# Second expert matmul with the weights stationary: outputs made transposed, copied out by ScalarE, turned back by TensorE

## The chip, the cores and the metric

The kernel runs on one core of a Trainium2 chip. The metric is device microseconds (us) of one launch, the median of several runs, lower is better. One extra execution is recorded by the hardware profiler; its trace gives the rows below. Engine names in the rows: PE is TensorE's matmul and PEld its load of the stationary operand, DVE is VectorE, ACT is ScalarE, POOL is GpSimd, SP is SyncE.

## The reference

Sixteen sequences of 224 tokens (512 wide) pass a sigmoid cross-attention over 750 context rows, and then a layer of eight experts, each token going to one of them. Only the experts matter here:

```python
h = _gelu(jnp.einsum('ecd,edf->ecf', buf, W1) + b1[:, None, :])
expert_out = jnp.einsum('ecf,efd->ecd', h, W2) + b2[:, None, :]
gathered = expert_out[routes, jnp.minimum(pos_tok, capacity - 1)]
final = jnp.where(keep[:, None], gathered, xs)
```

`e` runs over 8 experts, `c` over at most 448 slots of an expert, `d` over the width 512, `f` over 2048 hidden units. The expert matmuls are float32 made of three products of two-part operands (a rounded high part and the rest).

## The kernel before

The program first runs the attention for the 16 sequences, with the router of each, and then the experts one after another. All of the change lies in the experts.

An expert has 448 slots in four tiles of 112. How many of them hold tokens is known only on the chip: TensorE reads the count (`value_load`, L1348) and takes one of three arms of code, for one tile, for up to three, or for four (L1349 to L1355). The hidden units are cut into 8 chunks of 256, each of two halves `f` of 128.

For each chunk TensorE runs two steps. `hidden(e, c)` makes the hidden units of a chunk: for each half 12 matmuls (4 pieces of the width, 3 products), weights stationary, slots streaming (L1307), into one bank of `ps_four`. ScalarE applies gelu to it (L678), VectorE cuts it into high part and rest (`split_hidden`, L989 and L991). `outputs(e, c)` multiplies the hidden units with the second weights: for each half and each tile of 112 slots three matmuls with the 112 slots stationary and 512 output columns streaming (L1322), summed over all 16 halves in the tile's bank of `ps_scores` (`ps_y`). Rows of the trace thus show 24 matmuls for a `hidden` and 6, 18 or 24 for an `outputs` of one, three or four tiles. The order on TensorE is hidden of chunk c+1, then outputs of chunk c.

At the end of an expert (L1337 to L1344) TensorE makes the last hidden chunk, half of the outputs of the one before, the 16 transposes that turn the next expert's slots (`turn_slots`, L1291), the other half of these outputs, the next expert's hidden chunk 0, and the outputs of the last chunk. Then the loop over the experts jumps back, the next count is read, and the arm for it is entered at its hidden chunk 1.

The sums are taken from PSUM by VectorE in `results(e)` (L993): four instructions, one a tile, which add the residual `res_b` and write `y_sb`; they wait for `y_chunk` (the last outputs of the expert). In VectorE's order they stand in the next expert's chunk 0, behind its two `split_hidden` and ahead of the rest of the second weights' chunk 1 and the first weights' chunk 2 (L1002 to L1012). Each signals `y_ready`, for which the next expert's first outputs wait (L1320) and GpSimd, which scatters the rows to memory (`store`, L516).

ScalarE and VectorE also cut every chunk of both weights in two parts (`split_w1`, `split_w2`, L656 to L667 and L971 to L977), chunk by chunk, released by TensorE's progress. All queues are in program order; what ties them are the semaphores named in the code.

## Time and profile before

| | |
|---|---|
| runs | 1758.45, 1751.92, 1758.20 us (median 1758.2) |
| profiled execution | 1753.33 us, of which the span from first to last instruction is 1751.6 |
| TensorE busy (matmul) | 1666.6 us, 95% of the span |
| VectorE, ScalarE busy | 765.6 us (44%), 757.8 us (43%) |
| mean granted TensorE clock | 0.97 of full speed |
| the experts | from about 1184.9 us to the end |

The profile's chain that ended last is 90% TensorE; the outputs at L1322 hold 13% of the span in it, the hidden matmuls at L1307 another 13%. Matmuls overlap in the records, so the time that one takes in a row of them is read from the chain's pieces (24 matmuls in so many us) and not from the mean of single records.

### The profile page before, as it was taken

The page shows a single profiled execution, that of the slowest core. Times are in us where ns is not written, and L with a number is a line of the kernel's source. Part 1 is how long each engine was busy: PE and PEld are TensorE (multiplying, and loading weights), DVE is VectorE, ACT ScalarE, POOL GpSimd, SP SyncE. Part 2 cuts the span into 40 slices and gives each one's busy share as a digit, 9 for nine tenths or more (in the row PEclk, how much of TensorE's full clock was granted, in tenths as well). Part 3 has the DMA queues.
Part 4 walks back from the last instruction along what each step waited for, and adds up shares of the span by engine and source line. Part 5 has one row for each costly group of instructions (what it writes and reads, how often), then busy time and mean ns, then how long its engine had stood idle before and what let it go on. Part 6 is the DMA issues. An engine that isn't in the chain of part 4 may idle for free.

```text
span 1751.6 us, 33066 instructions
## 1 busy us (share of the span) xinstructions
PE 1666.6 (95%) x11760; PEld 1405.7 (80%) x11761; DVE 765.6 (44%) x1576; ACT 757.8 (43%) x1103; POOL 301.1 (17%) x310
## 2 busy tenths in 40 slices
PE   7999999999999999999999999829899999999986
PEld 7888888888888888888888888618687888888875
DVE  5224334334243243342442432238545456454596
ACT  3634634536446345354363453505233343332463
POOL 0001111011011110110101101122404041313143
PEclk9999999999999999999999999858999999999997
DMA  8546466475564654655646545624433344424361
GB/s 240 124 126 143 118 141 142 120 164 110 131 158 106 140 145 118 161 113 127 168 102 139 145 119 119 188 74 161 150 105 123 121 149 146 152 100 141 117 207 58
DMA packets 102287, 237.07 MB, mean 135 GB/s; under 512 B 28923, under 2 KB 31243, under 8 KB 102112
## 3 DMA queue, kind: packets, MB, share of 16 engines
q1 hardware_dynamic: 89408, 208.52, 44.0%
q0 software_dynamic: 12832, 27.88, 6.6%
q8 instruction: 34, 0.56, 0.1%
q14 instruction: 13, 0.11, 0.0%
HBM read 127.38 MB, written 22.05 MB: 85 GB/s over the span
## 4 chain that ended last, share of the span: by engine, by line
PE 90%; DVE 5%; issue 2%; DMA 1%; SPq 1%; POOL 0%; ACT 0%; DVEq 0%; POOLq 0%; ACTq 0%
PE ps_four L1085 15%; PE ps_four L1060 15%; PE ps_scores L1322 13%; PE ps_four L1307 13%; PE ps_scores L1120 11%; PE ps_four L1138 9%; PE ps_four L1103 5%; PE ps_four L1095 5%; DVE w_hl L723 2%; PE ps_four L1149 2%; PE ps_four L1109 1%; DVE hid_hl L989 1%; DVE hid_hl L723 1%; PE ps_four L1291 1%; DMA probs<-ctx_t 0%
## 5 line engine op out<-in xcount | busy, mean ns | idle before, releaser
L597 ACT ACTIVATE probs<-ps_scores 125x896 f32<-125x896 f32 x384 | 347.6, 919 | 147.0 <-PE ps_scores L1120 146.1
L1060 PE MATMUL ps_four<-ctx_hl,wk_hl 128*128 128x376 f32 x1488 | 300.2, 338 | 0.0
L1307 PE MATMUL ps_four<-xs_hl,w_hl 128*128 128x448 f32 (+2 forms) x1536 | 276.6, 337 | 18.3 <-issue 10.8
L1307 PEld LDWEIGHTS ps_four<-xs_hl,w_hl 128*128 128x128 f32 x1536 | 254.6, 195 | 42.8 <-issue 16.0
L1085 PE MATMUL ps_four<-wv_hl,ctx_hl 128*125 128x512 f32 x1152 | 272.5, 394 | 0.0
L1322 PE MATMUL ps_scores<-w_hl,hid_hl 128*112 128x512 f32 x1056 | 263.0, 401 | 6.5 <-DVE hid_hl L723 6.5
L1085 PEld LDWEIGHTS ps_four<-wv_hl,ctx_hl 128*125 128x125 f32 x1152 | 213.1, 185 | 52.8
L1060 PEld LDWEIGHTS ps_four<-ctx_hl,wk_hl 128*128 128x128 f32 x1488 | 246.9, 189 | 6.8 <-issue 5.4
L1120 PEld LDWEIGHTS ps_scores<-q_st,k_st 96*125 96x125 f32 x1536 | 205.1, 190 | 48.6 <-issue 35.2
L1120 PE MATMUL ps_scores<-q_st,k_st 96*125 96x224 f32 x1536 | 236.4, 282 | 5.5 <-DMA k_st<-kq_hl 4.7
L1322 PEld LDWEIGHTS ps_scores<-w_hl,hid_hl 128*112 128x112 f32 x1056 | 185.6, 178 | 61.8 <-DVE hid_hl L723 5.0
L723 DVE TENSOR_TENSOR w_hl<-w_raw,w_hl 128x1024 fp32r<-128x1024 f32 x128 | 157.7, 1273 | 136.0 <-ACT w_hl L667 135.1
L723 DVE TENSOR_TENSOR kq_hl<-ps_four,kq_hl 128x375 fp32r<-128x375 f32 x128 | 70.0, 548 | 333.4 <-ACT kq_hl L575 333.4
L585 ACT COPY v_sb<-ps_four 125x512 f32<-125x512 f32 x96 | 56.4, 588 | 294.3 <-PE ps_four L1085 294.3
L1138 PE MATMUL ps_four<-probs,v_sb 125*32 125x224 f32 x3072 | 174.2, 360 | 0.1
L667 ACT CAST w_hl<-w_raw 128x1024 fp32r<-128x1024 f32 x64 | 67.2, 1050 | 187.1 <-PE ps_scores L1322 187.0
L678 ACT ACTIVATE hid<-ps_four,b1s 128x448 f32<-128x448 f32 x128 | 81.2, 634 | 135.7 <-PE ps_four L1307 125.2
L1138 PEld LDWEIGHTS ps_four<-probs,v_sb 125*32 125x32 f32 x3072 | 87.2, 110 | 54.5 <-issue 16.5
L520 POOL DMA_INDIRECT out<-y_sb,tok x32 | 47.8, 1493 | 369.0 <-DVE y_sb L998 362.3
L575 ACT CAST kq_hl<-ps_four 128x375 fp32r<-128x375 f32 x128 | 60.4, 473 | 103.4 <-PE ps_four L1060 73.5
L1095 PE MATMUL ps_four<-tok_hl,wq_hl 128*128 128x224 f32 x768 | 98.5, 279 | 2.5 <-DVE tok_hl L723 2.5
L1095 PEld LDWEIGHTS ps_four<-tok_hl,wq_hl 128*128 128x128 f32 x768 | 92.3, 195 | 2.7 <-DVE tok_hl L723 2.7
(128 smaller groups left out, 1360.6 us busy)
## 6 DMA issues: line engine op xcount, KB each, us to landing
k_st<-kq_hl SPq DMA_DIRECT2D x768, 93.8 KB, 2.1
w_raw<-w SPq DMA_DIRECT2D x128, 512.0 KB, 4.3
q_st<-kq_hl SPq DMA_DIRECT2D x192, 112.0 KB
ctx_raw<-ctx_t SPq DMA_DIRECT2D x32, 375.0 KB, 4.5
x_in<-x SPq DMA_DIRECT2D x16, 448.0 KB, 3.9
x_res<-x SPq DMA_DIRECT2D x16, 448.0 KB
xrows<-rows POOLq DMA_DIRECT2D x16, 448.0 KB, 3.6
out<-xn POOLq DMA_DIRECT2D x16, 448.0 KB, 8.9
```

The lines of the kernel that those rows point to most:

```text
L597: nc.scalar.activation(probs[0:SP, i % PB].rearrange("p (a h) l -> p a (h l)", a=2), ps_s[0:SP, i % 2, :, 0:2 * L], ACT.Sigmoid).then_inc( ...
L667: nc.scalar.copy(w2_hl[:, c % 2, 0], w2_raw[:, c % 4]).then_inc(w2_hi, 1)
L678: nc.scalar.activation(hid[:, f % 2, :], ps_h[:, f % 4, 0:CAP], ACT.Gelu, bias=b1s[:, e, f:f + 1], scale=STRETCH).then_inc(gelu_done, 1)
L723: return v.tensor_tensor(dst, whole, hi.bitcast(F32), ALU.subtract)
L1060: last = mm(bank[:, 0:HALF + 1], w_hl["k"][:, a, k, g * P:(g + 1) * P], ctx_hl[:, c, k, h * (HALF - 1):h * (HALF - 1) + HALF + 1], start=( ...
L1085: last = mm(v_bank(b, t)[0:SP, :], ctx_hl[:, a, k, t * SP:(t + 1) * SP], w_hl["v"][:, c, k, :], start=(k == 0 and n == 0), stop=(k == KC - ...
L1095: last = mm(q_bank[i][:, part * L:(part + 1) * L], w_hl["q"][:, a, k, g * P:(g + 1) * P], tok_hl[:, c, k, :], start=(k == 0 and n == 0), s ...
L1103: last = mm(bank[0:TP, :], o_hl[:, a, g, i * TP:(i + 1) * TP], w_hl["o"][:, c, g, :], start=(g == 0 and n == 0), stop=(g == G - 1 and n == 2))
L1120: last = mm(ps_s[0:SP, i % 2, j // 2, (j % 2) * L:(j % 2 + 1) * L], k_st[0:96, g % 2, j, t * SP:(t + 1) * SP], q_st[0:96, j, g, :], start= ...
L1138: done = mm(o_out(g)[HD * j:HD * (j + 1), 0:L], v_sb[0:SP, t, HD * h:HD * (h + 1)], probs[0:SP, i % PB, j, :], start=(t == 0), stop=(t == ...
L1307: last = mm(ps_h[:, f % 4, 0:n_slots], w1_hl[:, c % 2, a, k, m * P:(m + 1) * P], xs_hl[:, d, k, 0:n_slots], start=(k == 0 and n == 0), sto ...
L1322: last = mm(ps_y[0:TP, i, :], hid_hl[:, f % 4, a, i * TP:(i + 1) * TP], w2_hl[:, c % 2, d, m, :], start=(f == 0 and n == 0), stop=(f == FT ...
```

## The change

The outputs of an expert with three or four tiles are made the other way round. A piece of 128 rows and 128 columns of the second weights is stationary, the slots of all the expert's tiles (336 or 448) stream, and the result lies transposed in `ps_y`: 128 output columns on the partitions, slots along the row, one bank for each of four pieces of the width. An expert with one tile keeps the old form.

ScalarE then copies the four banks to a new buffer `y_side` (`keep_outputs`, four copies for every expert, whatever its tiles), and TensorE turns them back into `ps_y` with 16 transposes (12 for three tiles), `turn_outputs`. `results` waits for these too. In TensorE's order the next expert's hidden chunk 0 now comes after the last outputs, and the turn after that.

```diff
         w2_hl = over(ctx, "w2_hl", [P, 2, 2, NF, D], F32R)
-        gap(ctx, "gap_ctx", 2 * KC * S - 4 * NF * D)
+        y_side = over(ctx, "y_side", [P, KC, CAP])
+        gap(ctx, "gap_ctx", 2 * KC * S - 4 * NF * D - KC * CAP)
...
+            def keep_outputs(e):
+
+                act.wait_ge(y_chunk, CH * (e + 1))
+                for k in range(KC):
+                    if k == 0 and not (isinstance(e, int) and e == 0):
+                        act.wait_ge(y_turned, e)
+                    nc.scalar.copy(y_side[:, k, :], ps_y[:, k, 0:CAP]).then_inc(y_kept, 1)
...
                         split_w1(e + (c + 1) // CH, (c + 1) % CH)
+                    if c == 0 and not first:
+                        keep_outputs(e - 1)
                     for f in (NF * c, NF * c + 1):
                         gelu(e, f)
...
             expert(E - 1, last=True)
+            keep_outputs(E - 1)
...
                 dve.wait_ge(y_chunk, CH * (e + 1))
+                dve.wait_ge(y_kept, KC * (e + 1))
+                dve.wait_ge(y_turned, e + 1)
                 dve.wait_ge(res_ready, e + 1)
...
-                    for i in range(tiles):
+                    for i in range(1 if tiles == 1 else KC):
                         if f == 0:
                             pe.wait_ge(y_ready, NST * e + i + 1)
                         for n, (a, d) in enumerate(three):
-                            last = mm(ps_y[0:TP, i, :], hid_hl[:, f % 4, a, i * TP:(i + 1) * TP],
-                                      w2_hl[:, c % 2, d, m, :], start=(f == 0 and n == 0), stop=(f == FT - 1 and n == 2),
+                            if tiles == 1:
+                                out_rows, left, right = ps_y[0:TP, 0, :], hid_hl[:, f % 4, a, 0:TP], w2_hl[:, c % 2, d, m, :]
+                            else:
+                                out_rows = ps_y[:, i, 0:tiles * TP]
+                                left = w2_hl[:, c % 2, d, m, i * P:(i + 1) * P]
+                                right = hid_hl[:, f % 4, a, 0:tiles * TP]
+                            last = mm(out_rows, left, right, start=(f == 0 and n == 0), stop=(f == FT - 1 and n == 2),
                                       skip_group_check=True)
+                            if tiles == 1 and f == FT - 1 and n == 1:
+                                last.then_inc(y_turned, 1)
...
+            def turn_outputs(e, tiles):
+
+                pe.wait_ge(y_kept, KC * (e + 1))
+                for i in range(tiles):
+                    for k in range(KC):
+                        last = nc.tensor.transpose(ps_y[0:TP, i, k * P:(k + 1) * P], y_side[:, k, i * TP:(i + 1) * TP],
+                                                   cst[:, C_ID:C_ID + P])
+                last.then_inc(y_turned, 1)
...
                 outputs(e, CH - 2, tiles, (1,))
+                outputs(e, CH - 1, tiles)
                 if not last:
                     hidden(e + 1, 0)
-                outputs(e, CH - 1, tiles)
+                if tiles > 1:
+                    turn_outputs(e, tiles)
```

TensorE, the end of the four-tile arm in the loop, before: the next expert's hidden (`w1_hl`, 448 slots), then two halves of outputs (`w2_hl`, 512 columns), then the jump and the reading of the next count.

```order
L1307 MATMUL ps_four<-xs_hl,w1_hl 128x448 [waits xs_lo]
L1307 MATMUL ps_four<-xs_hl,w1_hl 128x448 x11
L1317 REGISTER_ALU [waits w2_lo]
L1322 MATMUL ps_scores<-w2_hl,hid_hl 112x512 [waits h_lo]
L1322 MATMUL ps_scores<-w2_hl,hid_hl 112x512 x11
L1317 REGISTER_ALU
L1322 MATMUL ps_scores<-w2_hl,hid_hl 112x512 [waits h_lo]
L1322 MATMUL ps_scores<-w2_hl,hid_hl 112x512 x11
L1354 UNCONDITIONAL_BRANCH
L1360 REGISTER_ALU
L1360 COMPARE_AND_BRANCH
L1348 TENSOR_LOAD loads
```

The same place now:

```order
L1344 MATMUL ps_scores<-hid_hl,w2_hl 128x448 [waits h_lo]
L1344 MATMUL ps_scores<-hid_hl,w2_hl 128x448 x11
L1313 ISA
L1317 REGISTER_ALU [waits w1_lo]
L1322 MATMUL ps_four<-xs_hl,w1_hl 128x448 [waits xs_lo]
L1322 MATMUL ps_four<-xs_hl,w1_hl 128x448 x11
L1356 MATMUL ps_scores<-cst,y_side 112x128 [waits y_kept]
L1356 MATMUL ps_scores<-cst,y_side 112x128 x15
L1388 UNCONDITIONAL_BRANCH
L1394 REGISTER_ALU
L1394 COMPARE_AND_BRANCH
L1382 TENSOR_LOAD loads
```

The hidden chunk of the next expert has moved behind the last outputs, and 16 transposes stand between it and the jump.

ScalarE, the start of an expert's chunk 0 in the loop, now: the four copies stand between the rounding of the first weights' chunk 1 and the first gelu.

```order
L663 CAST w1_hl<-w1_raw 128x1024 [waits h_out]
L678 REGISTER_ALU
L681 REGISTER_ALU [waits y_chunk]
L682 COPY y_side<-ps_scores 128x448 [waits y_turned]
L682 COPY y_side<-ps_scores 128x448 x3
L685 REGISTER_ALU
L687 REGISTER_ALU [waits h_out]
```

Before, the cast was followed at once by the gelu's waits; the gelu now waits in the queue until the last outputs of the expert before are done and copied.

VectorE, the same chunk 0, now: the `results` wait for `y_kept` and `y_turned` as well.

```order
L736 TENSOR_TENSOR hid_hl<-hid,hid_hl 128x448 [waits h_hi]
L1009 REGISTER_ALU [waits y_chunk]
L1013 SCALAR_TENSOR_TENSOR y_sb<-ps_scores,res_b 112x512 [waits res_ready,y_turned,y_kept]
L1013 SCALAR_TENSOR_TENSOR y_sb<-ps_scores,res_b 112x512 x3
L736 TENSOR_TENSOR w2_hl<-w2_raw,w2_hl 128x1024 [waits w2_hi]
L985 REGISTER_ALU
L736 TENSOR_TENSOR w1_hl<-w1_raw,w1_hl 128x1024 [waits w1_hi]
```

Their place among the other instructions is the old one; what stands behind them is the rest of two chunks of weights.

## Rows read from the trace of the kernel before

**Rows 1.** Page, busy time of each engine (share of the span) x instructions.

```profile
span 1751.6 us, 33066 instructions
PE 1666.6 (95%) x11760; PEld 1405.7 (80%) x11761; DVE 765.6 (44%) x1576; ACT 757.8 (43%) x1103; POOL 301.1 (17%) x310
```

**Rows 2.** Page, costliest groups: the output matmuls, all eight experts.

```profile
L1322 PE MATMUL ps_scores<-w_hl,hid_hl 128*112 128x512 f32 x1056 | 263.0, 401 | 6.5 <-DVE hid_hl L723 6.5
```

**Rows 3.** Chain of waits, experts 1, 3, 6: start us, us, what.

```profile
1295.00 4.86 PE ps_four L1307 x24
1299.86 5.53 PE ps_scores L1322 x24
...
1313.01 1.54 PE ps_four L1291 x16
...
1443.54 4.17 PE ps_scores L1322 x18
1447.70 3.74 PE ps_four L1307 x24
...
1664.71 2.62 PE ps_four L1307 x24
1667.34 1.43 PE ps_scores L1322 x6
```

**Rows 4.** Timeline of TensorE: first matmuls behind the jump to another expert.

```profile
1241.40 6.52 PE L1307 MATMUL ps_four<-xs_hl,w_hl 128*128 128x448 f32 x24 [6.54 <-issue]
1329.61 6.68 PE L1307 MATMUL ps_four<-xs_hl,w_hl 128*128 128x448 f32 x24 [1.90 <-issue]
1415.91 3.90 PE L1307 MATMUL ps_four<-xs_hl,w_hl 128*128 128x336 f32 x24
1484.39 5.11 PE L1307 MATMUL ps_four<-xs_hl,w_hl 128*128 128x448 f32 x24 [2.41 <-issue]
```

**Rows 5.** DMA queues, instruction queue from 1322 to 1330 us: packets, MB, share.

```profile
q8 instruction: 2, 0.03, 2.7%
```

**Rows 6.** DMA queues, all that ran from 1500 to 1690 us.

```profile
q1 hardware_dynamic: 7222, 22.44, 34.3%
q0 software_dynamic: 2310, 4.10, 7.3%
```

**Rows 7.** Busy time by stretch: length, PE, PEld, DVE, ACT, POOL, PEclk, DMA share, GB/s.

```profile
1180.00:1183.60 3.60, 3.25 (x16) 2.90 (x16) 1.49 (x3) 1.65 (x4) 2.12 (x3) 0.50 0.18 32
1328.00:1336.00 8.00, 6.39 (x24) 5.79 (x25) 5.53 (x8) 2.38 (x3) 5.61 (x4) 0.79 0.54 169
1482.00:1490.00 8.00, 5.61 (x27) 5.12 (x28) 5.85 (x8) 3.00 (x4) 5.47 (x4) 1.00 0.46 158
```

**Rows 8.** Timeline of ScalarE: four casts of 448 columns out of PSUM.

```profile
1313.44 1.84 ACT L672 CAST xs_hl<-ps_four 128x448 fp32r<-128x448 f32 x4 [2.43 <-PE ps_four L1291]
```

**Rows 9.** Timeline of VectorE: results of experts 5, 6, 7, with what follows.

```profile
1653.99 2.48 DVE L998 SCALAR_TENSOR_TENSOR y_sb<-ps_scores,res_b 112x512 f32<-112x512 f32 x4 [3.72 <-PE ps_scores L1322]
1656.39 2.35 DVE L723 TENSOR_TENSOR w_hl<-w_raw,w_hl 128x1024 fp32r<-128x1024 f32 x2
...
1700.33 2.48 DVE L998 SCALAR_TENSOR_TENSOR y_sb<-ps_scores,res_b 112x512 f32<-112x512 f32 x4
1702.72 2.35 DVE L723 TENSOR_TENSOR w_hl<-w_raw,w_hl 128x1024 fp32r<-128x1024 f32 x2
...
1740.53 2.48 DVE L998 SCALAR_TENSOR_TENSOR y_sb<-ps_scores,res_b 112x512 f32<-112x512 f32 x4 [2.71 <-PE ps_scores L1322]
```

**Rows 10.** Timeline of TensorE: where it waits for VectorE at the experts' ends.

```profile
1228.35 5.12 PE L1307 MATMUL ps_four<-xs_hl,w_hl 128*128 128x448 f32 x24 [2.32 <-DVE xs_hl L723]
1658.80 3.46 PE L1307 MATMUL ps_four<-xs_hl,w_hl 128*128 128x112 f32 x24 [0.78 <-DVE w_hl L723]
1693.54 5.12 PE L1307 MATMUL ps_four<-xs_hl,w_hl 128*128 128x448 f32 x24 [1.57 <-DVE xs_hl L723]
1705.13 2.89 PE L1307 MATMUL ps_four<-xs_hl,w_hl 128*128 128x112 f32 x24 [1.02 <-DVE w_hl L723]
```

More of the change, by code:

```diff
@@ L247, in whole @@
         y_chunk, y_ready = sem("y_chunk"), sem("y_ready")
+        y_kept, y_turned = sem("y_kept"), sem("y_turned")
         res_ready = sem("res_ready")
@@ L1039, in _ @@
             for i in range(NST):
-                v.memset(ps_y[0:TP, i, :], 0.0).then_inc(y_ready, 1)
+                v.memset(ps_y[:, i, :], 0.0).then_inc(y_ready, 1)
             split_slots(0)
```

## The prediction

> **What bounds the kernel now.** I read the page's busy times first: TensorE is busy 95% of the span [rows 1], so what counts is its own work and the places where it stops. The chain of waits over the experts, from about 1185 us on, shows which. In an expert of four tiles the chain is nothing but TensorE: 24 hidden matmuls in 4.86 us, 24 output matmuls in 5.53 us, over and over [rows 3]. That is 202.5 ns for a matmul with 448 columns streaming and 230.4 ns for one with 512. With 336 columns it is 3.74/24 = 156 ns, with 512 in groups of 18 it is 232 ns. So in these experts a streamed column costs 0.43 to 0.46 ns, and the weights' load is hidden: the same hidden matmul with only 112 columns still takes 2.62/24 = 109 ns [rows 3], the floor that loading 128 columns of weights and short streams leave.
>
> The 1056 output matmuls [rows 2] are 48 per tile, 22 tiles in all. By the lengths of the groups in the chain the experts have, in order, 1, 4, 4, 3, 4, 4, 1, 1 tiles. So the change turns round the outputs of experts 1 to 5 and leaves 0, 6 and 7.
>
> The timeline then shows where TensorE stops between experts: gaps of 6.54, 1.90 and 2.41 us that nothing released ("issue"), at the jumps into experts 1, 2 and 4; the other four jumps have none, as the one at 1415.91 [rows 4]. The stretch of the second has DMA on the instruction queue [rows 5], and from 1500 to 1690 us, over two jumps without a gap, that queue moved nothing [rows 6]. I take the gaps for the fetch of code that isn't held yet. After the 1.90 gap the granted clock was 0.79 over 8 us, a mean of the half and the full level (1.2 and 2.4 GHz), and the 24 matmuls took 6.68 us; after the 2.41 gap it stayed at 1.00 and they took 5.11 [rows 4, 7]. A fall of the clock thus costs 1.6 us.
>
> **Outputs, the gain.** Now all 24 matmuls of a chunk stream 448 columns past 128 columns of weights, the very shape of the hidden matmuls. I take their 4.86 us: 0.67 us less per chunk, 8 chunks, 4 experts: 32 x 0.67 = -21.4 us. In the expert of three tiles 18 matmuls of 512 become 24 of 336: 4.17 becomes 3.74, 8 x 0.43 = -3.4 us. More instructions, fewer columns (8,064 instead of 9,216 a chunk). Both sums are on TensorE, which is alone on the path there. ScalarE and VectorE have the same work per chunk in the experts of one tile, where a chunk takes 2.62 + 1.43 = 4.05 us [rows 3]; in the 9.7 and 7.5 us that chunks will have here they stay covered.
>
> **Turning back, on the path.** Sixteen transposes with 112 columns streaming took 1.54 us in the midst of matmuls [rows 3]. The new ones stream a 128-column identity: 1.54 x 128/112 = 1.76 us. Four times 1.76 and once 12/16 of it (1.32) is +8.4 us. Bounds: the old 1.54 throughout, 7.3 us; or the half clock throughout, as the sixteen from 1180 us on, 3.25 us for 112 columns [rows 7], 3.7 for 128, 17.6 us. Only the first is near: they follow 24 matmuls without a stop.
>
> **The copies, hidden but for the last.** Four casts of 448 columns from PSUM took 1.84 us on ScalarE [rows 8]. They start when the last outputs end, while TensorE does the moved hidden chunk of 4.86 us, so the turn finds them done with 3 us to spare. If that hidden chunk didn't stand there it would be 1.9 us for each of five experts, 9.5 us. Behind the copies in ScalarE's queue waits the gelu, which needs the first half of that hidden chunk, 2.43 us after the outputs: still later than the copies. In the last expert nothing covers them: the results at 1740.53 [rows 9] wait for 1.84 and a handing over of some 0.1 more, +2.0 us.
>
> **The new waits of VectorE.** Its results now start when the turn ends, 4.86 + 1.76 us after the outputs. Queued behind them are the rests of the second weights' chunk 1 and the first weights' chunk 2, for which hidden chunk 2 waits. Results and rests take 2.48 + 2.35, some 4.8 us [rows 9]. Meanwhile TensorE has hidden chunk 1 and outputs 0, 9.7 us with four tiles and 7.5 with three: covered, and so are the four `y_ready`, there after 2.5. The jump into expert 6 (one tile) has only 2.62 + 1.43 = 4.05 us of work [rows 3], so 0.8 us stay uncovered; it waits 0.78 there now [rows 10]. No difference. The moved hidden chunk brings gelu and split of the next expert later by the outputs' 4.86, but its end still stands 1.76 + 3.74 us or more ahead of outputs 0. On GpSimd the stores wait for the same results, and the gathers behind them in its queue: they move with TensorE's own delay and have a whole expert's time. SP's loads are released by the weights' splits, which move by less than their slack.
>
> **Two one-tile ends.** After experts 0 and 6 the last outputs now fill part of TensorE's wait for the slots (2.32 and 1.57 us [rows 10]). In front of expert 7 that brings nothing: the next stop, 1.02 us at 1705.13, is set by results and rests on VectorE, which start from the gelu of the hidden chunk at its old time. In front of expert 1 the 6.54 gap follows; ended by a fetch, it would end when it does now. I take 0, bounds -1.4 (six outputs) and 0.
>
> **The jumps, the disputed cost.** What stands ahead of the jump hides part of it, as TensorE still works when its sequencer is further on. These were long outputs; now they are 16 short transposes. If the sequencer is ahead by some sixteen matmuls, they were worth 16 x 0.230 = 3.7 us and are now worth 1.76: 1.9 us less cover. Where there is a gap already it grows by that; where there is none, perhaps not at all. Bounds: 0, and 1.9 us at all five jumps behind turned experts plus three falls of the clock of 1.6 each, 14.3 us. I take two jumps, into experts 2 and 4, which have gaps now: +3.9 us.
>
> The Trainium skill (TensorE: Matmul & The Clock Gate, section Architectural detail: the array is 16× 32×32, not 1× 128×128) gives TensorE a queue of 64 instructions. 
>
> **Sum.** -21.4 - 3.4 + 8.4 + 2.0 + 3.9 = -10.5 us. Against the profiled execution, 1753.3 us, that is 1742.8. The three runs lie from 1751.9 to 1758.5 with their median 4.9 above it, so I add half of that: 1745 us. A difference under 0.5%, some 9 us, can't be told from none for this kernel.
>
> **Rivals.**
> (a) The jumps cost nothing more: without the 3.9 the sum is -14.4, and with the -1.4 in front of expert 1, -15.8: 1737 to 1744. For it: four of seven jumps show no gap at all, so there is cover to spare. Against: those with gaps have none.
> (b) The ends eat the gain: all five jumps lose their 1.9 and the clock falls after three of them, 14.3 in place of 3.9: about -0.1, 1753 to 1758, no change. For it: a stop of 1.9 us was enough for 0.79 of the clock. Against: [rows 6], no fetch over two such jumps.
> (c) Slower: the loop's code no longer stays. Its matmuls grow from 768 to 832 (3-tile arm 268 to 316, 4-tile arm 304 to 320), and if the end of the loop then pushes out its head, every jump fetches. At the price of the jump into expert 1, 6.54 and a clock loss of 1.6, seven jumps cost 57.0 instead of the present 10.85 + 3.2 = 14.05, so +43, and with -14.4 for the rest +28.6: 1782 to 1787. It decides from the point at which more than two further jumps show such a gap. Against: fetches stop from expert 4 on, so the present code finds room, and the growth is 8%.
> The Trainium skill (Runtime: NRT & Kernel Launch, section Instruction fetch mechanics) says that a taken branch to a page that isn't held must wait for its DMA. By that rule (c) is possible; the trace agrees in that fetches lie at gaps.
> (d) The change doesn't do what it says: outputs with the weights stationary keep 230 ns. Then a chunk stays at 5.53, three tiles at 24 x 0.230, and the costs remain: over +14. Against: L1307 is the same shape at 202.5 ns.
>
> **Chances.** Forecast 0.52, (a) 0.20, (b) 0.20, (c) 0.06, (d) 0.02. The forecast's own range is 1738 to 1751. The range for 8 in 10 reaches down to a fast execution under (a), 1734, and up to (b) with the transposes dearer, 1759. Faster by over 0.5% holds all of (a) and some 0.9 of the forecast's 0.52, for its -10.5 is not far over the 9 us: 0.67. Within 0.5%: the rest of it and (b), 0.25. Slower: (c) and (d), 0.08.
>
> **What would show it.** In the changed trace an `outputs` of four tiles should be 24 matmuls in 4.86 us and one of three tiles 24 in 3.74, the turn 16 in 1.76 straight behind the hidden matmuls with no wait for ScalarE. The distance from turned slots to turned slots in expert 5 should fall by 8 x 0.67 - 1.76 = 3.6 us. The last results should start 2.0 us after the last outputs. The gaps into experts 2 and 4 should be some 4 us. It is wrong if the turn waits for `y_kept`, if hidden chunk 2 waits for VectorE after four-tile experts, or if jumps into 3, 5 or 6 show gaps and the instruction queue moves data there.

## The result, and the profile after

The changed kernel takes 1753.9 us against 1759.2 of the kernel before, both medians of 20 runs in turns; the ratio is 0.9963, interval [0.9946, 0.9980]. That is 0.37% less, where 0.8% was forecast (1745). The prediction took under 0.5% for no change; over 20 runs each the interval leaves out 1, so a small gain is there, some 5 us where 10.5 were summed up. Its profiled execution took 1750.9 us, with a span of 1749.2.

The page, span and busy times, for [rows 1]:

```profile
span 1749.2 us, 33369 instructions
PE 1658.9 (95%) x11884; PEld 1437.1 (82%) x11885; DVE 759.6 (43%) x1576; ACT 771.5 (44%) x1135; POOL 301.8 (17%) x310
```

TensorE is busy 7.7 us less, but the span is only 2.4 us shorter: some of what was saved has become idle. Below the chain of waits from expert 1 to the end of expert 3 (start, us, what), for [rows 3]:

```profile
1252.66 4.85 PE ps_four L1322 x24
1257.52 4.85 PE ps_scores L1344 x24
...
1322.18 1.75 PE ps_scores L1356 x16
...
1415.62 3.75 PE ps_scores L1344 x24
...
1474.45 1.31 PE ps_scores L1356 x12
```

L1322 is `hidden`, L1344 `outputs`, L1356 the turn. A four-tile `outputs` takes 4.85 us and no longer 5.53, a three-tile one 3.75 and no longer 4.17, the turns 1.75 and 1.31. The end of the kernel, on ScalarE and VectorE, for the last row of [rows 9]:

```profile
1736.16 1.84 ACT L682 COPY y_side<-ps_scores 128x448 f32<-128x448 f32 x4 [2.22 <-PE ps_scores L1344]
1738.09 2.48 DVE L1013 SCALAR_TENSOR_TENSOR y_sb<-ps_scores,res_b 112x512 f32<-112x512 f32 x4 [2.97 <-ACT y_side L682]
```

The results start 1.93 us after the copies do, so the tail is longer by about the predicted 2.0. What was not in the sum stands on TensorE's timeline, for [rows 4, 10]; the bracket is the idle time ahead and what ended it:

```profile
1241.13 6.68 PE L1322 MATMUL ps_four<-xs_hl,w_hl 128*128 128x448 f32 x24 [4.58 <-issue]
1328.15 7.63 PE L1322 MATMUL ps_four<-xs_hl,w_hl 128*128 128x448 f32 x24 [4.22 <-issue]
1411.64 3.98 PE L1322 MATMUL ps_four<-xs_hl,w_hl 128*128 128x336 f32 x24
1475.51 5.09 PE L1322 MATMUL ps_four<-xs_hl,w_hl 128*128 128x448 f32 x24
1561.68 6.98 PE L1322 MATMUL ps_four<-xs_hl,w_hl 128*128 128x448 f32 x24 [4.96 <-DVE w_hl L736]
...
1644.51 2.87 PE L1322 MATMUL ps_four<-xs_hl,w_hl 128*128 128x112 f32 x24
...
1683.81 7.74 PE L1322 MATMUL ps_four<-xs_hl,w_hl 128*128 128x448 f32 x48 [0.97 <-DVE xs_hl L736]
1695.39 5.34 PE L1322 MATMUL ps_four<-xs_hl,w_hl 128*128 128x112 f32 x24 [2.35 <-DVE w_hl L736]
1703.19 5.20 PE L1322 MATMUL ps_four<-xs_hl,w_hl 128*128 128x112 f32 x24
```

The first six are the first matmuls behind the jumps into experts 1 to 6. The gap into expert 1 has shrunk from 6.54 to 4.58, that into expert 2 has grown from 1.90 to 4.22, the one into 4 (2.41) is gone, and one of 4.96 stands at expert 5, where there was none. The profile names VectorE for that one, but what it finished there is not what this `hidden` waits for (chunk 1 of the first weights, cut earlier); with VectorE's order changed, further down, the gap stays at 4.90. The instruction queue moved data in just this stretch:

```profile
q8 instruction: 3, 0.05, 1.7%
```

That is the DMA view from 1550 to 1562 us (packets, MB, share); over such a jump the kernel before had none [rows 6]. The jumps into 3, 4 and 6 show no gap, though they too read the count behind 16, 12 and 16 transposes. The last two rows of the timeline are hidden chunks 2 and 3 of the last expert: the stop ahead of chunk 2 is 2.35 us instead of 1.02 [rows 10], and the 24 matmuls of 112 columns take over 5 us instead of 2.89. The granted clock says why, last but two column of the stretches (as [rows 7]):

```profile
1328.00:1336.00 8.00, 7.85 (x26) 7.14 (x27) 1.80 (x3) 0.74 (x2) 3.69 (x4) 0.65 0.64 220
1562.00:1570.00 8.00, 8.00 (x32) 7.26 (x32) 1.54 (x4) 1.27 (x2) 2.86 (x5) 0.77 0.59 211
1695.00:1703.00 8.00, 7.61 (x30) 6.99 (x31) 6.50 (x11) 1.39 (x3) 4.84 (x3) 0.53 0.73 262
1703.00:1711.00 8.00, 8.00 (x33) 7.19 (x32) 4.37 (x6) 3.26 (x4) 5.12 (x5) 0.50 0.50 149
```

Behind the gaps the clock is part of the time at its half level, in the last expert for nearly 16 us on end.

To see what each place costs, the span is cut where an expert's slots are turned: from the first of the 16 transposes of expert e (L1291 before, L1306 after) to the first of expert e+1 or the end, in us of the profiled executions. "Straight" are the two kernels without jumps, "best loop" is the one with shorter loop and four-tile arm first, both further down. A profile is one execution, and that of the best loop is its fastest, 12 us under its median.

| expert (tiles) | before | after | straight before | straight after | best loop |
|---|---|---|---|---|---|
| 0 (1) | 43.4 | 46.1 | 45.0 | 45.0 | 49.8 |
| 1 (4) | 89.2 | 81.6 | 82.7 | 75.3 | 77.0 |
| 2 (4) | 88.4 | 88.0 | 84.6 | 81.0 | 81.0 |
| 3 (3) | 68.0 | 66.0 | 68.0 | 66.0 | 65.4 |
| 4 (4) | 85.3 | 78.8 | 82.6 | 78.9 | 79.4 |
| 5 (4) | 84.6 | 88.0 | 84.6 | 81.0 | 81.0 |
| 6 (1) | 48.6 | 47.5 | 48.5 | 47.2 | 47.0 |
| 7 (1) | 63.9 | 72.5 | 64.2 | 69.2 | 62.3 |

And since a single execution hides how often the clock falls, a second table over all executions: mean span times mean granted clock is taken as the time at full clock, the rest as what the low clock cost. This is an accounting, in which part of a stop at low clock counts as clock too.

| kernel (executions) | mean span | at full clock | low clock |
|---|---|---|---|
| before (33) | 1756.2 | 1700.8 | 55.4 |
| after (20) | 1750.9 | 1688.8 | 62.2 |
| straight before (12) | 1743.9 | 1693.9 | 50.0 |
| straight after (6) | 1722.5 | 1678.6 | 43.9 |
| after, divided results (6) | 1745.0 | 1688.8 | 56.1 |
| after, best loop (6) | 1731.2 | 1680.4 | 50.8 |

(The kernel before, measured with each of these, has 1700.1 to 1701.3 at full clock, and 54.6 to 57.6 for the low clock.)

The changed kernel saves 12.0 us at full clock, near the 10.5 of the sum, and gives 6.8 back through the clock. So by this table all of what is missing is clock.

### The profile page after: what moved, and what is told of

It reads as the page before. It is cut to its first block, busy times and chain, and to the rows that moved or that the text cites. A ratio compares the mean times of both kernels' runs of the same rounds, so it can differ in the third digit from the quotient of the medians.

```text
span 1749.2 us, 33369 instructions
## 1 busy us (share of the span) xinstructions
PE 1658.9 (95%) x11884; PEld 1437.1 (82%) x11885; DVE 759.6 (43%) x1576; ACT 771.5 (44%) x1135; POOL 301.8 (17%) x310
## 4 chain that ended last, share of the span: by engine, by line
PE 90%; DVE 4%; issue 2%; DMA 1%; SPq 1%; ACT 1%; POOL 0%; DVEq 0%; ACTq 0%; POOLq 0%
PE ps_four L1100 15%; PE ps_four L1075 15%; PE ps_four L1322 14%; PE ps_scores L1344 12%; PE ps_scores L1135 11%; PE ps_four L1153 9%; PE ps_four L1110 5%; PE ps_four L1118 5%; DVE w_hl L736 2%; PE ps_four L1164 2%; PE ps_four L1124 1%; DVE hid_hl L1002 1%; PE ps_four L1306 1%; PE ps_scores L1356 0%; DVE y_sb L1013 0%
## 5 line engine op out<-in xcount | busy, mean ns | idle before, releaser
L1322 PE MATMUL ps_four<-xs_hl,w_hl 128*128 128x448 f32 (+2 forms) x1536 | 286.6, 346 | 23.5 <-DVE w_hl L736 11.3
L1322 PEld LDWEIGHTS ps_four<-xs_hl,w_hl 128*128 128x128 f32 x1536 | 264.5, 203 | 44.3 <-issue 21.6
L736 DVE TENSOR_TENSOR w_hl<-w_raw,w_hl 128x1024 fp32r<-128x1024 f32 x128 | 161.9, 1305 | 126.1 <-ACT w_hl L669 125.4
L1344 PE MATMUL ps_scores<-hid_hl,w_hl 128*128 128x448 f32 (+1 forms) x960 | 192.2, 355 | 0.0
L587 ACT COPY v_sb<-ps_four 125x512 f32<-125x512 f32 x96 | 56.4, 588 | 294.3 <-PE ps_four L1100 294.3
L1344 PEld LDWEIGHTS ps_scores<-hid_hl,w_hl 128*128 128x128 f32 x960 | 173.8, 188 | 11.2
L1002 DVE CAST hid_hl<-hid 128x448 fp32r<-128x448 f32 x128 | 61.8, 483 | 89.4 <-ACT hid L688 88.9
```

Source lines behind the costliest of these rows:

```text
L736: return v.tensor_tensor(dst, whole, hi.bitcast(F32), ALU.subtract)
L1002: v.tensor_copy(hid_hl[:, f % 4, 0, :], hid[:, f % 2, :]).then_inc(h_hi, 1)
L1322: last = mm(ps_h[:, f % 4, 0:n_slots], w1_hl[:, c % 2, a, k, m * P:(m + 1) * P], xs_hl[:, d, k, 0:n_slots], start=(k == 0 and n == 0), sto ...
L1344: last = mm(out_rows, left, right, start=(f == 0 and n == 0), stop=(f == FT - 1 and n == 2), skip_group_check=True)
```

## Experiments

The theories: T1, the jumps between experts, with fetches of code and the half clock behind them, eat the missing gain. T2, the ends of the one-tile experts do, above all the last one. T3, the moved hidden chunk costs time by itself in the experts of three and four tiles. Ratios are to the kernel before, run on the same chip in turns with the kernels of the experiment.

**Shorter loop, with and without the change.** In both kernels the code of the three arms is shortened, from 832 pairs of weight load and matmul to 580 (before: 768 to 528; the 516 of the second expectation is a miscount):

```diff
-                for c in range(2):
-                    hidden(e, c + 1, tiles)
-                    outputs(e, c, tiles)
-                with pe.Fori(0, (CH - 4) // 2) as p:
-                    for c in range(2, 4):
+                hidden(e, 1, tiles)
+                outputs(e, 0, tiles)
+                with pe.Fori(0, (CH - 2) // 2) as p:
+                    for c in range(1, 3):
...
-                hidden(e, CH - 1, tiles)
-                outputs(e, CH - 2, tiles, (0,))
```

> The changed kernel with a shorter loop over the experts: in each arm chunks 1 to 6 of the outputs run in one inner loop of three passes (before: chunks 2 to 5 in two passes, the others written out), and the turning of the next slots follows all of chunk 6. Pairs of load and matmul in the loop body: 580 instead of 832. Same arithmetic. Theory 1 (the gain that is missing went into code fetches at the jumps between experts, 13.8 us of gaps in the profile against 10.85 before, and into the half clock behind them, some 6 against 3): the gaps shrink to under 1 us each once every arm has been entered, the instruction queue is idle from expert 3 on, and the time falls by 13 to 20 us against the changed kernel, to a ratio of 0.985 to 0.990 to the kernel before. Rival (the loss is in the last expert, where TensorE now stops 2.35 us instead of 1.02 for VectorE and runs at half clock after it): at most a few us, ratio 0.994 to 0.997.

> The kernel before with the same shorter loop (516 pairs instead of 768). Theory 1: its gaps go as well, 10.85 us and some 3 of clock, so a ratio of 0.990 to 0.993; and the shorter changed kernel then stands 12 to 16 us below this one, the sum of the change without the jumps (-14.4). Rival (last expert): this one gains as said, but the shorter changed kernel stands only 4 to 9 us below it, since the last expert's loss stays.

Measured: 1745.0, ratio 0.9939 [0.9908, 0.9970] after, and 1763.3, 1.0032 [1.0016, 1.0048] before. The first is in time not told from the change itself (0.9963), and short of the 0.985 to 0.990 that T1 expected. Its gap into expert 5 is gone, those into 1 and 2 stay (5.21 and 4.27). In the kernel before, the gaps into 2 and 4 go, and from 1300 to 1690 us its instruction queue moves nothing; only the jump into 1 still stops (3.15 and 1.55 us). But the edit puts the transposes straight ahead of the next hidden chunk 0, and TensorE then stops 1.72 us ahead of it in five experts, for the cut slots; so as a whole it is slower. The changed order has the last outputs at that place. What follows: less code, fewer fetches, for T1, but not all of it.

**Old order at the one-tile ends.** The hidden chunk again ahead of the last outputs in the one-tile arm, and no copies for experts 6 and 7 (right for this data only):

```diff
+                if tiles == 1 and not last:
+                    hidden(e + 1, 0)
                 outputs(e, CH - 1, tiles)
-                if not last:
+                if tiles > 1 and not last:
                     hidden(e + 1, 0)
```

> The changed kernel with the one-tile experts as they were: next hidden chunk 0 ahead of the last outputs in the one-tile arm, and no copies for the last two experts (which have one tile here; their results don't wait for them). Rival (last expert): the stop at the last expert's hidden chunk 2 is 1.0 us again and its clock stays up, 2.0 us of copies go too: 7 to 9 us less than the changed kernel, ratio about 0.991. Theory 1: only the copies' 2.0 us, ratio about 0.995, and the distance from the last expert's first chunk to the end is as much under the changed kernel's in some executions as over.

Measured: 1751.1, 0.9963 [0.9948, 0.9979], no faster than the change itself. The stop is back at its size and the clock stays up behind it, on TensorE's timeline:

```profile
1706.05 2.89 PE L1320 MATMUL ps_four<-xs_hl,w_hl 128*128 128x112 f32 x24 [1.03 <-DVE w_hl L735]
```

But the gaps into 1, 2 and 5 were 5.11, 4.13 and 5.56, so T2 alone does not do.

**The move alone.** The kernel before, only with `hidden(e + 1, 0)` behind `outputs(e, CH - 1, tiles)` in every arm:

```diff
+                outputs(e, CH - 1, tiles)
                 if not last:
                     hidden(e + 1, 0)
-                outputs(e, CH - 1, tiles)
```

> The kernel before with only the order changed: the next expert's hidden chunk 0 behind the last outputs in every arm; outputs as before, no copies, no turn. Rival (last expert): slower than before by 3 to 6 us, all of it in the last expert. Theory 1: the work ahead of a jump is 24 hidden matmuls (4.86 us) in place of 24 outputs (5.53), so the gaps are the old ones within 1 us and the time is the old one within 2 us.

Measured: 1765.3, 1.0044 [1.0018, 1.0069], 7 to 8 us slower. About the missing gain, with none of the new copies or transposes: costed at nothing in the prediction. Whether by T1, T2 or T3 the next three tell.

**No jumps.** Here TensorE's experts are written out one after another for the counts of this data, in the kernel before, after, and before with the move:

```diff
-            with pe.Fori(0, E - 1) as e:
-                expert(e)
-            expert(E - 1, last=True)
+            for e, tiles in enumerate((1, 4, 4, 3, 4, 4, 1, 1)):
+                arm(e, tiles, e == E - 1)
```

> Kernel before with TensorE's eight experts written out one after another for the counts of this data (1, 4, 4, 3, 4, 4, 1, 1 tiles): no count is read, no jump leads from expert to expert; the short loops within an expert stay. T1 (fetches at the jumps and the half clock behind them cost the missing gain): the gaps of 6.5, 1.9 and 2.4 us at the experts' heads go, and with them some 2 us of half clock; 8 to 13 us below before, ratio 0.9925 to 0.9955, TensorE's stops of 2.3, 0.8, 1.6 and 1.0 us for VectorE stay. T2 (the ends of the one-tile experts) and T3 (the place of the hidden chunk) say nothing of this kernel. Rival: straight code must be fetched as well, since every expert's code is new; then gaps of 2 to 6 us stand at more places and it is no faster.

> Kernel after with TensorE's experts written out straight in the same way. T1: with no jumps in either, the full gain shows: 13 to 15 us below the straight kernel before, 20 us or more below before (ratio 0.984 to 0.988), the gaps into experts 1, 2 and 5 gone. T2 (one-tile ends): 10 us below the straight kernel before, the stop of 2.35 us in the last expert and 5 us of half clock there stay. T3 (the moved hidden chunk costs 7 us by itself): only 6 to 9 us below the straight kernel before.

> Kernel before, straight, with only the next expert's hidden chunk 0 moved behind the last outputs. With jumps this edit alone cost 7.7 us against before. T1: it costs nothing here, within 3 us of the straight kernel before. T3: it costs 5 to 8 us here too. T2: 2 to 4 us, in the stops at the ends of experts 5, 6 and 7, where VectorE's results and what follows them come later.

Measured: before 1747.0, 0.9930 [0.9906, 0.9954]; after 1723.5, 0.9814 [0.9776, 0.9853]; move alone 1751.0, 0.9953 [0.9924, 0.9981]. Without jumps the change is worth 23.5 us, not 5.4. The sum without its jump term gives 14.4; by the second table the means differ by 15.3 at full clock and 6.1 by the clock. In the first table the straight kernels differ by 3.6, 3.7 and 3.6 us in experts 2, 4 and 5, the 8 x 0.67 - 1.76 of the prediction, and by 2.0 in expert 3. No gap is left at any head (the first matmuls behind the place of a jump). So T1 holds, and T3 falls: with the move alone, experts 2 to 5 took 84.7, 68.0, 82.6 and 84.7, within 0.1 of the straight kernel before. What the move costs there lies in the one-tile experts, TensorE's timeline of expert 6:

```profile
1651.40 4.72 PE L1307 MATMUL ps_four<-xs_hl,w_hl 128*128 128x112 f32 x24 [2.34 <-DVE w_hl L723]
...
1679.77 5.37 PE L1307 MATMUL ps_four<-xs_hl,w_hl 128*128 128x112 f32 x24 [4.63 <-DVE w_hl L723]
```

A stop of 2.34 for the weights where the straight kernel before has 0.78, and slow matmuls behind it: 56.4 us for this expert against 48.5. In the medians the 4 us of the move are within the intervals.

**Three edits together.** After, with the shorter loop, the turn between the two halves of the moved hidden chunk, and each result waiting only for the copy it reads:

```diff
-                    hidden(e + 1, 0)
+                    hidden(e + 1, 0, parts=(0,))
                 if tiles > 1:
                     turn_outputs(e, tiles)
+                if not last:
+                    hidden(e + 1, 0, parts=(1,))
```

> Kernel after with three edits: the short loop body as in the shorter kernel after (1745.0), the turn of the outputs between the two halves of the next expert's hidden chunk 0, so that long matmuls stand between it and the jump, and each result waiting only for the copy it reads, which lets the last expert's four results start behind one copy instead of four. T1: the gaps into experts 1 and 2 (5.2 and 4.3 us) shrink by 2 us each, with the last results 1.3 us earlier: 1738 to 1741, ratio 0.988 to 0.992. T2, T3: the gaps stay, 1743 to 1745.

Measured: 1750.3, 0.9954 [0.9925, 0.9984], no gain over the shorter loop. With twelve long matmuls between the turn and the jump the gap into 2 is still 3.57 (4.27 without). So longer work ahead of the jump covers little of it: cover is not the point. The gap into 1, behind a one-tile arm, is 5.24 (5.21 without).

**Old ends in straight code.**

> Kernel after, straight code without jumps from expert to expert, and the one-tile experts in the order of the kernel before (next hidden chunk ahead of the last outputs, no copies by ScalarE for experts 6 and 7, whose results wait for the outputs alone). T2 (the new order at the one-tile ends, and the copies in the tail, cost time in the last expert): the stretch from the slots of expert 7 to the end, 69.2 us in the straight kernel after and 64.2 in the straight kernel before, falls to 63 to 65; TensorE's stop ahead of hidden chunk 2 of expert 7 is 1.0 instead of 2.37 us; the whole 4 to 6 us below the straight kernel after, 1718 to 1720. Rival: the length of that stretch follows the clock, which varies from one execution to the next, and not the order; then only the 2 us of the tail go, 1720 to 1723.

Measured: 1725.1, 0.9840 [0.9808, 0.9872], not told from the straight kernel after, where T2 expected 1718 to 1720. The profile agrees with T2 in the last expert: expert 7 took 64.0 us, not 69.2, its stop was 1.03; but experts 1 and 6 took 77.5 and 49.4, not 75.3 and 47.2, because the last outputs no longer fill TensorE's wait for the slots. In these single executions the new order gains 2.2 us at each of two ends, and loses 3 in the last expert beside the 2 of the tail.

**Four-tile arm first.** After, with only the order of the three arms in the code changed:

```diff
-                with pe.If(load <= TP):
-                    arm(e, 1, last)
+                with pe.If(load > 3 * TP):
+                    arm(e, NST, last)
...
-                    with pe.If(load <= 3 * TP):
+                    with pe.If(load > TP):
                         arm(e, 3, last)
                     with pe.Else():
-                        arm(e, NST, last)
+                        arm(e, 1, last)
```

> Kernel after with the three arms in the other order in the code: the one for four tiles directly behind the reading of the count, then that for three, then that for one. Nothing else differs. T1 as fetches of code that isn't held (places in the code decide): the gaps move, that into expert 2 or 5 (4.2, 4.96 us) goes, as the four-tile arm is now reached without a branch over the others; 1741 to 1749. T1 as lost cover (long matmuls ahead of the jump replaced by short ones): the gaps into experts 1, 2 and 5 stay within 1 us, 1752 to 1756.

Measured: 1747.1, 0.9941 [0.9921, 0.9961], in time not told from the change itself. The gaps into 1, 2 and 5 are gone and stand at three other places, the heads of experts 0, 4 and 7:

```profile
1199.33 5.36 PE L1322 MATMUL ps_four<-xs_hl,w_hl 128*128 128x112 f32 x24 [4.92 <-issue]
...
1477.39 7.50 PE L1322 MATMUL ps_four<-xs_hl,w_hl 128*128 128x448 f32 x24 [6.49 <-issue]
...
1693.97 5.34 PE L1322 MATMUL ps_four<-xs_hl,w_hl 128*128 128x112 f32 x24 [7.85 <-issue]
```

Neither the work ahead of the jumps nor the waits were touched, only where code lies.

**One arm for all.** Both kernels with the four-tile arm for every expert (448 slots computed whatever the count), the loop kept and no arm chosen:

```diff
-                load = pe.value_load(loads[0:1, bass.ds(e, 1)])
-                with pe.If(load <= TP):
-                    arm(e, 1, last)
...
+                arm(e, NST, last)
```

> Kernel before with the four-tile arm for every expert, whatever its count: the loop stays, no count is read and no arm is chosen. More work than before, so the time is longer, 1860 to 1880. With one arm alone its code is held after the first pass: no gap at a jump from expert 3 on under T1 as fetches; under T1 as lost cover gaps of 1.9 us at jumps as before.

> Kernel after with the four-tile arm for every expert, loop kept, no arm chosen. By the terms of the prediction without jumps: 64 chunks x 0.67 = 42.9 us of outputs, 8 turns of 1.76 = 14.1 and 2.0 of the tail, so 26.8 us below the same kernel before. T1 as fetches: 25 to 29 below, no gaps from expert 3 on. T1 as lost cover: gaps of 2 us at each of seven jumps, only 12 to 15 below. T3 (the moved hidden chunk costs 7 us for five experts): 15 to 18 below.

Measured: 1875.9 and 1849.5, so 26.4 us, where the terms of the prediction give 26.8. From turned slots to turned slots, on the timelines of the one before and the one after:

```profile
1516.91 1.70 PE L1291 MATMUL ps_four<-cst,xs_in 112*128 112x112 f32 x16
1601.56 1.70 PE L1291 MATMUL ps_four<-cst,xs_in 112*128 112x112 f32 x16
```

```profile
1420.41 1.70 PE L1306 MATMUL ps_four<-cst,xs_in 112*128 112x112 f32 x16
1501.36 1.70 PE L1306 MATMUL ps_four<-cst,xs_in 112*128 112x112 f32 x16
```

That is 84.65 against 80.95: 3.7 us an expert, the straight kernels' value, and in neither a stop at any of seven jumps. A jump back to code that is still held costs nothing, with 16 short transposes ahead of it as with 24 long matmuls. These kernels read no count; the jumps into 3, 4 and 6 of the kernel after read it behind transposes and don't stop either.

**Remedies.** First, VectorE writes one result, then the rests of the weights, then the other three results; TensorE is untouched:

```diff
-                        results(e - 1)
+                        results(e - 1, (0,))
...
+                    if c == 0 and not first:
+                        split_w1(e, 2)
+                        results(e - 1, range(1, NST))
```

> Kernel after with one edit in VectorE's order: behind the next expert's first chunk it writes the first of the four results, then the rests of the second weights' chunk 1 and the first weights' chunk 2, and only then results two to four; TensorE's order is untouched. T2 (the stop ahead of hidden chunk 2 of the one-tile experts, 2.35 us in the last one, lets the clock fall): that stop shrinks by three results, 1.86 us, to some 0.5, the 24 matmuls behind it take 2.9 instead of 5.3, and the stretch from the slots of expert 7 to the end falls from 72.5 to 65 to 68; the whole 1747 to 1750. Rival (the clock in the last expert falls whatever stands ahead): the stop shrinks and the stretch stays at 70 to 73, no faster than after. The gaps into experts 1, 2 and 5 stay in both.

Measured: 1746.7, 0.9926 [0.9897, 0.9955]. By the second table the time at full clock is the same 1688.8 as after, and the low clock costs 56.1 in place of 62.2 (the intervals of the two ratios just overlap). The stop is small, the clock full behind it, and expert 7 takes 68.0 us in place of 72.5:

```profile
1693.86 2.89 PE L1325 MATMUL ps_four<-xs_hl,w_hl 128*128 128x112 f32 x24 [0.57 <-DVE w_hl L736]
```

Then the shorter loop with the four-tile arm first in the loop (one-tile arm first in the last expert's copy), the same with divided results and results that wait for one copy each, and the kernel before with the four-tile arm first and divided results:

> Kernel after with the shorter loop body (1745.0) and, in the loop alone, the four-tile arm first in the code; the copy for the last expert keeps the one-tile arm first. T1 as fetches: one gap of some 5 us at the first one-tile arm, in a stretch that is at half clock anyway, none into 1, 2, 4, 5 and 7; 1732 to 1740. If the arms push each other out even in the shorter code, gaps into 3 and 4 take the place of those into 1 and 2: 1743 to 1748.

> The one before this with the divided results on VectorE, each result also waiting only for the copy it reads. T1 and T2 together: no stop over 1 us at the heads of experts 1 to 7 and the tail 1.3 us shorter; 1724 to 1735, near the straight kernel after (1723.5) without knowing the counts. If only one of both is right, 1736 to 1742.

> Kernel before with the four-tile arm first in the loop and the divided results on VectorE, but its own outputs and its own loop body: what the same two edits are worth without the change. T1: its gaps into 1 and 2 go, one at the first one-tile arm comes: 1748 to 1755; the change itself is then worth 14 us or more between this kernel and the one before this. Rival: the remedies are all of it, and this kernel is as fast as that, within 5 us.

Measured: 1733.7, 0.9860 [0.9820, 0.9901]; 1729.6, 0.9845 [0.9810, 0.9879]; and 1753.1, 0.9963 [0.9942, 0.9985]. In the first, one pair of stops at the first one-tile arm (3.99 and 1.01 us) is all that is left of gaps at the heads, and from 1300 to 1690 us the instruction queue moved one packet, where the kernel after moved 16. The one:

```profile
q8 instruction: 1, 0.02, 0.0%
```

The second beats both kernels, before by 28.3 us and after, by the two ratios, by some 21; it reads the counts on the chip as they do, and lies some 6 us above the straight one. The remedies are worth 4.9 us without the change, and the change together with the shorter loop 23.4 beside them; what the change alone is worth there is not shown. In the kernel before with these remedies the gaps into 1, 2 and 4 are gone, one of 6.27 stands in expert 0, and expert 6 takes 55.5 us in place of 48.6, with a stop of 4.66 for the weights. In the profile of the first, however, a stop of 2.45 stood in the last expert with full clock behind it: such a stop lets the clock fall often, not always, and the times of that kernel spread over 22 us. In two more profiles a stop of that length let the clock fall for little: 24 matmuls in 3.09 us behind 2.53 (three edits together), and in 3.08 behind 2.42 (the move alone).

## Why the prediction missed

*Outputs, turn, copies, tail.* As worked out: 4.85, 3.75, 1.75 and 1.31 us, no wait for the copies, 2.0 in the tail. The sum without its jump term, -14.4, agrees with the kernels without gaps: -15.3 at full clock in straight code (-23.5 in the medians), and 26.4 for 26.8 with one arm.

*Waits of VectorE.* Right for the experts of three and four tiles; the stop ahead of hidden chunk 2 of expert 6 was 0.83, where 0.8 was said.

*The jumps, the step that failed.* Two gaps were to grow by 1.9 each, into 2 and 4, and nothing was put down for the clock behind them; its falls stood only in a bound. On the timelines the gaps are 6.54 + 1.90 + 2.41 = 10.85 us before and 4.58 + 4.22 + 4.96 = 13.76 after, 2.9 more. That this is near 3.9 is luck: into 2 the gap is the 4 us that were said, but the one into 4 went, that into 1 shrank and a new one came at 5. The clock behind them is the part that was left out: over the 5.11 us of full clock [rows 4] the 24 matmuls behind the gaps took 3.0 us more before and 6.0 after. So the jumps cost 5.9 us more, not 3.9. (By the first table, loop less straight, it is 13.0 and 20.3, 7.3 more, of which 1.5 is a fall of the clock in expert 1 of the straight kernel before, shown below.) And the reason was wrong. Lost cover made no gap: the kernels with one arm stop at no jump, and the kernel after doesn't stop at the jumps into 3, 4 and 6. The runs point to fetches of code no longer held: where the gaps fall changes with the length of the arms and with the order in which they lie, and the instruction queue moves data at them. Rival (c) named that mechanism, but priced it only for all seven jumps at once; it came at one new jump and one longer gap. [Rows 6] were read as a sign that code stays from expert 4 on, which was true only of that layout. The prediction's own mark of being wrong, a gap at expert 5 with data on the instruction queue, came.

The Trainium skill (Runtime: NRT & Kernel Launch, section Instruction fetch mechanics) says that code is fetched ahead in sequence and that a taken branch to a page that isn't held must wait. The runs agree on both: the straight kernel after fetched too, 18 packets from 1185 us on, and never stopped at an expert's head, and changing only the order of the arms moved gaps of 4.2 to 5 us to other places. The Trainium skill's queue of 64 (TensorE: Matmul & The Clock Gate, section Architectural detail: the array is 16× 32×32, not 1× 128×128), from which the prediction drew an estimated 2.1 us of lost cover, shows no such effect here: behind 16 transposes the jumps into 3 and 6 left no gap.

*Two one-tile ends, put at 0 with bounds -1.4 and 0.* Wrong on both sides. In front of expert 1 the filled wait was worth more than its bound. In straight code expert 1 takes 7.4 us less. Its stretch holds six and a half chunks of turned outputs and no turn, 4.4 us; 1.4 is the shorter stop, and 1.6 the clock, which no longer fell behind that stop (24 matmuls took 6.65, now 48 take 9.94). The straight kernel before, and after:

```profile
1231.31 6.65 PE L1307 MATMUL ps_four<-xs_hl,w_hl 128*128 128x448 f32 x24 [2.49 <-DVE xs_hl L723]
```

```profile
1230.23 9.94 PE L1322 MATMUL ps_four<-xs_hl,w_hl 128*128 128x448 f32 x48 [1.09 <-DVE xs_hl L736]
```

In the loop it takes 7.6 less: the same 4.4 and 1.4, and 2.0 by the smaller gap, less 0.2 of clock.

In the last expert the distance from hidden chunk 0 to chunk 2 is 11.58 us (1683.81 to 1695.39), as before (1693.54 to 1705.13 [rows 10]), just as the step said. But the outputs that used to lie in it now stand ahead, so the same time holds a longer stop, 2.35 for 1.02, and behind it the clock falls. Expert 7 grew by 8.6 us, 2.0 of them the tail. The sum priced stops by their length alone.

*Together.* The first table, against what outputs, turns and tail give in each stretch, has 3.5 us more in the stretches of experts 2, 4 and 5 than the jump term, 6.6 in the last expert, and 2.7 in expert 0, where TensorE's order is the old one and the clock differs from execution to execution; against that 3.2 less in expert 1 and 1.8 in expert 6. That makes 7.8 of the 8.1 us between the -10.5 of the sum and the -2.4 of these two executions. Over all executions the mean spans differ by 5.3, so 5.2 us are missing, and by the second table that is the clock: 6.8 lost, where the sum had put nothing. The measured time lies inside the range for 8 in 10, outside the forecast's own 1738 to 1751, and nearest to rival (b); of that rival's mechanism only the three falls of the clock came, not a loss at all five jumps, so that its number fits is luck.

*Open.* Why one stop of some 2.4 us lets the clock fall and another does not; and how much of expert 7's 72.5 us is the order and how much the chance of one execution: 69.2 straight, 68.2 with the shorter loop, 62.3 in the best.

## What to carry to other kernels

Where TensorE's code loops over arms of different length, price a change by what it does to the code's length and layout; a shorter loop with the most used arm first took away three gaps of 4 to 5 us, each with some 1.6 to 2.5 us of half clock behind it, and left one at the first one-tile arm. A piece of work moved out of a wait does not shorten the wait, and the longer stop may cost more in clock than in idle time; compare mean span times granted clock over all executions, which splits the two. Where a term is confirmed in every row and the total is not, test the change in code without the jumps: it shows at once whether the term or its surroundings failed.

## What had not been expected of the hardware

A gap of 4 to 6.5 us for fetched code cost 6 to 9 us in all, by the clock behind it (expert 4 with the four-tile arm first: 88.0 us against 78.9, for a gap of 6.49). From 1185 us on the instruction queue moved 21 packets of about 16 KB before and 27 after, 5 and 6 in the kernels with one arm, 7 in the best loop, but 16 and 18 in the straight kernels, without one gap: it is not the number of fetches that costs, but, as far as these runs show, a jump that must wait for one. The DMA view of the straight kernel after, and of the one-arm kernel after:

```profile
q8 instruction: 18, 0.29, 0.2%
```

```profile
q8 instruction: 6, 0.10, 0.1%
```

The last expert, the same matmuls in the same order but for the shorter loop, lasted 72.5 us in the kernel after and 62.3 in the best loop. The stretches, after and then best loop:

```profile
1676.70:1749.20 72.50, 52.47 (x265) 45.36 (x265) 48.94 (x67) 30.79 (x44) 21.72 (x14) 0.75 0.24 81
```

```profile
1658.04:1720.30 62.26, 43.08 (x263) 36.96 (x261) 46.77 (x64) 30.13 (x43) 21.82 (x14) 0.86 0.28 95
```

The granted clock over them is 0.75 and 0.86: the low clock costs 18.1 us of the one and 8.7 of the other, so 9.4 of the 10.2 us between them are the clock's; TensorE's busy time differs by the same 9.4 (52.47 and 43.08).
